# VectorE's order around an attention step, and one step more of lag for the transposes

**Trace summary.** One profiled execution on the slowest core, in us unless ns is written; L12 is line 12 of the kernel. 1 busy time (PEld: TensorE's weight loads), 2 busy tenths in 40 slices (PEclk: granted clock), 3 DMA queues, 4 the chain that ended last, 5 costly groups with the idle time before them and its releaser, 6 DMA issues.

```text
span 1982.7 us, 28943 instructions; the slowest of 8 cores (1975.1 to 1982.7 us)
## 1 busy us (share of the span) xinstructions
PE 1907.1 (96%) x10768; PEld 985.8 (50%) x10768; DVE 511.2 (26%) x1527; ACT 388.7 (20%) x998; POOL 144.0 (7%) x265
## 2 busy tenths in 40 slices
PE   3699999999999999999999999999999999999999
PEld 2544556565665656544444444444444444444444
DVE  3534454545555454411010000101001010000101
ACT  2411434434343443520000000000000000000000
POOL 2000000000000000000000000000000000000000
PEclk9999999999999999999999999999999999999999
DMA  9276443453745445354444444444565555555551
GB/s 220 75 130 105 85 80 76 86 101 64 131 77 100 76 86 111 69 101 75 75 77 80 77 75 75 76 79 79 108 148 116 97 108 109 102 117 96 117 98 41
DMA packets 101943, 188.24 MB, mean 95 GB/s; under 512 B 44576, under 2 KB 54176, under 8 KB 100656
## 3 DMA queue, kind: packets, MB, share of 16 engines
q0 software_dynamic: 37184, 134.40, 40.2%
q1 hardware_dynamic: 62320, 47.81, 8.6%
q10 hardware_dynamic: 2304, 4.20, 0.6%
HBM read 294.53 MB, written 12.65 MB: 155 GB/s over the span
## 4 chain that ended last, share of the span: by engine, by line
PE 89%; DVE 4%; DVEq 3%; issue 2%; DMA 2%; ACT 1%; POOL 0%; SPq 0%; ACTq 0%; POOLq 0%
PE bank L431 53%; PE bank L533 22%; PE bank L543 6%; PE bank L424 4%; DMA w<-w_slots 2%; PE ps_t L460 1%; DVEq L603 1%; DVE x1s L600 1%; DVE tA L599 1%; ACT xn_tok L706 1%; DVE xr L605 1%; DVEq L648 1%; DVE stats L556 1%; DVE sm L641 0%; PE ps_s L451 0%
## 5 line engine op out<-in xcount | busy, mean ns | idle before, releaser
L431 PE MATMUL bank<-xn,w 128*128 128x512 bf16 (+1 forms) x5376 | 1136.8, 372 | 0.2 <-DMA w<-w_slots 0.2
L431 PEld LDWEIGHTS bank<-xn,w 128*128 128x128 bf16 x5376 | 520.7, 98 | 572.3 <-issue 0.7
L533 PE MATMUL bank<-h_hi,w 128*128 128x512 bf16 x1312 | 288.4, 379 | 0.0
L398 POOL DMA_DIRECT2D w<-w_slots x250 | 132.1, 530 | 1792.8 <-PE bank L431 1119.7
L533 PEld LDWEIGHTS bank<-h_hi,w 128*128 128x128 bf16 x1312 | 128.2, 98 | 155.0
L625 DVE TENSOR_TENSOR h_hi<-tg,bank 128x512 bf16<-128x512 f32 x82 | 56.4, 688 | 511.4 <-PE bank L431 511.4
L533 PE MATMUL bank<-h_lo,w 128*128 128x512 bf16 x736 | 164.1, 379 | 1.3 <-DVE h_hi L625 1.3
L424 PE MATMUL bank<-w,xn 128*128 128x256 bf16 x1152 | 137.9, 281 | 25.8 <-DMA w<-w_slots 14.7
L689 DVE SCALAR_TENSOR_TENSOR ob<-bank,bo_sb,tg 128x512 f32<-128x512 f32 x32 | 24.0, 751 | 505.8 <-PE bank L543 505.8
L735 ACT ACTIVATE tg<-bank 128x512 f32<-128x512 f32 x82 | 49.0, 597 | 506.4 <-PE bank L431 506.4
L424 PEld LDWEIGHTS bank<-w,xn 128*128 128x128 bf16 x1152 | 113.9, 100 | 43.4 <-issue 27.8
(11 more groups left out here) (58 smaller groups left out, 943.0 us busy)
## 6 DMA issues: line engine op xcount, KB each, us to landing
w<-w_slots POOLq DMA_DIRECT2D x256, 512.0 KB, 5.2
u_tok<-u_ext SPq DMA_DIRECT2D x9, 1024.0 KB, 9.0
ut<-u_t SPq DMA_DIRECT2D x32, 256.0 KB, 4.6
out_t<-ob SPq DMA_DIRECT2D x32, 256.0 KB, 2.8
k_c<-xr SPq DMA_DIRECT2D x192, 24.0 KB, 1.9
q_pad<-xr SPq DMA_DIRECT2D x128, 32.0 KB, 2.6
o_scr<-o_buf ACTq DMA_DIRECT2D x16, 256.0 KB, 4.9
o_sb<-o_scr SPq DMA_DIRECT2D x1, 4096.0 KB, 26.5
```

What stands on the lines that cost most here:

```text
L398: g.dma_start(out=ring[i % NSLOT_RING][:], in_=d_w[i]).then_inc(s_w[i % NSLOT_RING], 16)
L431: ins = t.matmul(p[:, 0:ln], w[:, kc * 128:(kc + 1) * 128], xn[:, kc, lo:lo + ln], start=(kc == 0), stop=(kc == 15))
L533: ins = t.matmul(pg[hf][:], w[:, ic * 128:(ic + 1) * 128], hid(s * 16 + ic)[:, hf * 512:(hf + 1) * 512], start=(s == 0 and ic == 0), stop= ...
```

**Old kernel.**

| what | before |
|---|---|
| time, median of 3 runs | 1984.4 us (1984.24 to 1985.87) |
| the profiled execution's own time | 1984.27 us |
| its span, slowest core (others 1975.1 to 1982.6) | 1982.7 us |
| TensorE (PE) busy | 1907.1 us, 96% |
| VectorE (DVE) busy | 511.2 us, 26% |
| ScalarE (ACT) busy | 388.7 us, 20% |
| TensorE busy from 130 to 805 us (four stretches) | 656.7 of 675 us |
| granted TensorE clock, by core | 0.996 to 0.998 |

**Computes.**

```python
xn = layernorm(x)
qkv = xn @ Wqkv.T + bqkv                  # 32 heads of 64 features, rope on q and k
# attention in a band: blocks of 64 queries see 3 blocks of 64 keys and 16 sinks
s_band = where(mask, einsum('bhnqd,bhnkd->bhnqk', Qb, Kband) * scale, -inf)
s_sink = einsum('bhnqd,hsd->bhnqs', Qb, sinks) * scale
p = softmax(concatenate([s_sink, s_band], -1))
O = p[..., :S] @ sinks + p[..., S:] @ Vband
s = O @ Wo.T + bo
h = silu(gate) * up                       # gate, up = xn @ w_gate_up.T, 8192 each
g = silu(h @ w_down.T)
out = x + s * g                           # x: (2, 4096, 2048)
```

**Modification.** VectorE serves the attention step behind a unit first and evicts the unit after it. The transposes and weighted sums run one step later (4 and 5 steps behind the scores in place of 3 and 4), and the probabilities and their row sums have four buffers in place of three.

```diff
-LAG = 4
+LAG = 5
...
-    rs = [sb(f"rs{i}", [128, 2], F32) for i in range(3)]
+    rs = [sb(f"rs{i}", [128, 2], F32) for i in range(4)]
...
-    p_bf = [sb(f"p{i}", [128, 2 * SW], BF16, at) for i in range(3)]
+    p_bf = [sb(f"p{i}", [128, 2 * SW], BF16, at) for i in range(4)]
...
# TensorE, at step j
-                        if 3 <= j < NPT + 3:
-                            transposes(j - 3)
                         if 4 <= j < NPT + 4:
-                            weighted(j - 4)
+                            transposes(j - 4)
+                        if 5 <= j < NPT + 5:
+                            weighted(j - 5)
...
# VectorE
                 for k, (kind, x, i) in enumerate(stage_units(st)):
+
+                    for j in steps_after(st, k):
+                        if j < NPT:
+                            maxima(j)
+                        if 2 <= j < NPT + 2:
+                            normalise(j - 2)
                     if kind == "v" and st >= 1:
                         evict_values(x, i)
                     elif kind == "q" and i >= 2 or kind == "k" and i >= 3:
                         rotate(kind, x, i)
...
                     elif kind == "u":
                         hidden(x, i, st > NG)
-                    for j in steps_after(st, k):
-                        if j < NPT:
-                            maxima(j)
-                        if 2 <= j < NPT + 2:
-                            normalise(j - 2)
...
# ScalarE, exponentials(j)
-                if j >= 3:
-                    sc.wait_ge(s_tp, j - 2)
+                if j >= 4:
+                    sc.wait_ge(s_tp, j - 3)
...
# ScalarE, at step j
-                        if 3 <= j < NPT + 3:
-                            evict_transposes(j - 3)
-                        if 4 <= j < NPT + 4 and j % 2 == 1:
-                            evict_weighted(j - 4)
+                        if 4 <= j < NPT + 4:
+                            evict_transposes(j - 4)
+                        if 5 <= j < NPT + 5 and j % 2 == 0:
+                            evict_weighted(j - 5)
```

More of the change, by code:

```diff
@@ L456, in transposes @@
                     t.wait_ge(s_pt, j)
-                p = p_bf[j % 3]
+                p = p_bf[j % 4]
                 for n, col in enumerate((0, 128, 208, 288)):
@@ L646, in normalise @@
                 v.wait_ge(s_ex, j + 1)
-                v.reciprocal(rc[j % 2][:], rs[j % 3][:])
+                v.reciprocal(rc[j % 2][:], rs[j % 4][:])
                 v.drain()
-                p = p_bf[j % 3]
+                p = p_bf[j % 4]
                 v.tensor_scalar_mul(p[:, 0:SW], p[:, 0:SW], rc[j % 2][:, 0:1])
@@ L740, in exponentials @@
                 sc.wait_ge(s_mx, j + 1)
-                if j >= 3:
-                    sc.wait_ge(s_tp, j - 2)
+                if j >= 4:
+                    sc.wait_ge(s_tp, j - 3)
                 for hh in range(2):
                     cols = slice(hh * SW, (hh + 1) * SW)
-                    ins = sc.activation(p_bf[j % 3][:, cols], sm[j % 2][:, cols], AF.Exp,
+                    ins = sc.activation(p_bf[j % 4][:, cols], sm[j % 2][:, cols], AF.Exp,
                                         bias=n2[j % 2][:, hh:hh + 1], scale=-1.0,
-                                        accum_out=rs[j % 3][:, hh:hh + 1])
+                                        accum_out=rs[j % 4][:, hh:hh + 1])
                 ins.then_inc(s_ex, 1)
```

**Outcome.** Change in run time: -0.99%.

The changed kernel takes 1967.06 us (executions of 1963.88, 1967.06 and 1967.83 us) against 1985.82 us for the kernel before beside it: ratio 0.9901, 95% interval 0.9885 to 0.9918, so 0.8% to 1.2% faster. Executions in which the cores of one die showed a lower granted clock than those of the other are left out of the numbers of every kernel here (three of the changed kernel's six).

What follows compares the result with a forecast made beforehand. TensorE was taken to bound the kernel, busy for 1907.1 us; 1984.4 us less 17 to 18 us of waits plus about 1 us of crowding gave 1968 us, range 1964 to 1977.

Steps and rivals of the forecast that it cites:

- Where the waits come from: Attention part: a rotation, about 3 us of VectorE, precedes products TensorE needs; 26 waits, 16.8 us, 0.65 us each.
- Twice over: Attention steps: products precede the rotation, and transposes run a step later, at least one more unit (2.6 us) in hand.
- The late evictions: At the 40 rotations, evictions hold banks; TensorE waits 0.65 us each, 26 us against 17 gained: 1993 us; slower 0.04.
- The sum: Whole kernel: 1984.4 us, less 17 to 18 for TensorE's waits, plus about 1 for crowding, gives 1968 us.
- crowding in the last attention stage: Last attention stage: the extra lag adds a step there, costing perhaps 1 us.
- the waits that the prediction feared: Transposes' single PSUM tile, or a bank: another wait ending little later than the removed one makes the gain less.

**Why the prediction was right.**

The main cause of the gain is that TensorE no longer waits for VectorE's products. In the kernel before, its transposes sat idle for 18.2 us until VectorE had scaled the probabilities; in the changed kernel for 1.8 us, none of it released by VectorE, and the time fell from 1985.82 to 1967.06 us (ratio 0.9901, 0.9885 to 0.9918). Forecast were 1968 us and a fall of 16 to 17 us. The mechanism was right; that the number came so close is in part luck, as the last point here tells.

- **Where the waits come from.** The prediction put them down to the rotation of a q or k unit, some 3 us or more of VectorE's time, that stood ahead of the maxima and products of the step behind the same unit. That holds, and the count fits: by the kernel's schedule 26 of the 40 rotations have a step directly behind them (four in each of stages 2 to 7, two in stage 1), and 26 waits lay between 130 and 810 us. With two more VectorE instructions in every rotation of the kernel before, these 26 waits grew from 16.8 to 42.8 us, just the 20 x 0.94 + 6 x 1.20 = 26.0 us that the instructions last, and the kernel took 2020.05 to 2021.28 us. The one wait more of the kernel before, 1.45 us in the last attention stage, has no rotation ahead of it: two steps stand behind one unit there. In the changed kernel the same two instructions cost nothing (1964.94 to 1965.98 us).

- **"Twice over".** The prediction said that the change takes the waits away both by the order and by the lag. Each half does it alone: with VectorE's order alone the kernel took 0.9889 of the time before (0.9871 to 0.9907), with the lag and the fourth buffers alone 0.9898 (0.9882 to 0.9914). The whole change is no better than either, since a wait can be taken away only once. The order alone needs no extra buffer, and leaves out the extra step at the end of the attention part; the intervals of the times do not tell the two apart, but the traces do: from the first scores to the last weighted sums the kernel with VectorE's order alone took 663.8 us, the whole change 665.3 us, and the kernel before 685.3 us.

- **The late evictions.** The strongest way to a slower kernel that the prediction named was that units evicted after the step hold their PSUM banks too long. No such wait is in the trace of the changed kernel, and rotations longer by another 0.94 to 1.20 us brought none. A bank is needed again four units later, and that is ample here.

- **The size.** The sum was 17 to 18 us for the waits, less about 1 us of crowding in the last attention stage, and the range reached further towards a smaller gain. From the first scores to the last weighted sums the gain was larger than that: 685.3 us became 665.3 us on the cores whose granted clock stayed at 1.00, 20.0 us less. The term that was too small is the waits, which were taken at the idle time that the row lists. A stage became 3.3 us shorter (86.71 to 83.42 us), while its four waits add up to 2.6 us. Without a wait the transposes start 0.08 us after the start of the last matmul of the scores, which the trace shows as 0.24 us long; a wait is counted from that end, and the 0.17 us of overlap lost with it stands in no row. For 27 waits that is 4.6 us, so that 18.2 + 4.6 = 22.8 us went away. The Trainium skill, Perfetto Trace Analysis, section Tensor Engine Instruction (MATMUL, LD_WEIGHTS), says that the end of a matmul in the profile is worked out from its size and is not observed; the trace shows only that the next matmul starts 0.16 us before that end, and no run here shows where the true end lies.

- **The crowding, and the kernel's time.** The crowding was taken too small as well: TensorE's waits for ScalarE in the last stage rose from 0.7 to 2.8 us, by 2.1 us against about 1 us. They are in part the waits that the prediction feared, for the transposes' single PSUM tile, but they came in the last stage alone. By this account the attention part should lose 20.7 us, and it lost 20.0 us. The slowest core of the profiled execution gained less in all, 16.4 us (1982.7 to 1966.3 us): a stretch at a granted clock of 0.50 in its last attention stage took about 1.6 us, and its first scores came 1.8 us later, for a start that differs from core to core in both kernels (165.0 to 172.7 us before, 165.6 to 174.5 us after). So two sizes were off in opposite ways, and what lies outside the sum brought the kernel's time nearer to it (a fall of 18.8 us by the medians).

**What to carry to other kernels.**

When the busiest engine runs its list in order and waits for another engine's in-order list, look at what stands ahead of the awaited instruction in that other list: a long eviction that nobody needs soon can go behind a short product that is needed now, or the consumer can go a step later. Try the cheaper of the two first, since either took the whole 1% here, and both together took no more; here the order alone, which needs no buffer and no extra step, was also 1.4 us shorter in the attention part. Price a wait of TensorE by the distance of the starts on either side, or by the period of a repeated stage, and not by the listed idle time alone.

**What was not expected of the hardware.**

A longer wait of TensorE cost more than its length. In the kernel before, a wait of 1.27 us behind a q rotation left the granted clock at 1.00, and the unit after it took 3.45 us. With two more VectorE instructions in the rotation the wait was 2.50 us, the granted clock of the unit after it was 0.67 on average and 0.50 in its middle (1.2 GHz in place of 2.4 GHz), and the unit took 5.14 us. On the profiled core six such waits cost 9.5 us on top of the 26.0 us by which all waits had grown. The waits behind k rotations in the same kernel, 1.4 us each, left the clock at 1.00. The Trainium skill, TensorE: Matmul & The Clock Gate, section What's actually happening, says that the clock is at its lower level by default and that activity brings the higher one; the trace agrees in that the drop follows TensorE's idle time (1.10 us busy of 3.60 us in the stretch before it).

The length of a wait does not settle it alone. On each of the other seven cores of that run five of the six waits of about 2.5 us were followed by a clock of 0.50, and one was not. In the changed kernel 1.39 us of waiting for ScalarE, with 0.28 us more behind a few matmuls, was followed by a clock of 0.50 on two cores of eight, while the same waits on the other six were not. What decides between them no run here shows.

So the kernel before stood close to a second loss: 1.2 us more of VectorE's work in a q rotation lowered TensorE's clock as well. The changed kernel is free of it there, and meets it on some cores in the last attention stage, through the waits that the extra lag brings; with VectorE's order alone no core showed it there.
